# A chunked linear recurrence: state kept every 32 tokens instead of every 8, with 32x32 matmuls inside

**Trace summary.** One profiled execution on the slowest core, in us unless ns is written; L12 is line 12 of the kernel. 1 busy time (PEld: TensorE's weight loads), 2 busy tenths in 40 slices (PEclk: granted clock), 3 DMA queues, 4 the chain that ended last, 5 costly groups with the idle time before them and its releaser, 6 DMA issues.

```text
span 190.1 us, 2641 instructions; the slowest of 8 cores (173.5 to 190.1 us)
## 1 busy us (share of the span) xinstructions
PE 178.9 (94%) x792; PEld 138.4 (73%) x792; DVE 136.0 (72%) x286; ACT 104.6 (55%) x251; POOL 104.7 (55%) x114
## 2 busy tenths in 40 slices
PE   7499999999999999999999999999999976979993
PEld 7398888688888977887785496889884455877451
DVE  2585948342799443937798699979998899698361
ACT  2115278794559696815699979978420134322400
POOL 8209619783509398052995999966050358252510
PEclk9889888888888888888888888888888887688999
DMA  5999991000000096000000000003000000000011
GB/s 117 284 323 288 229 228 36 2 2 0 0 3 0 12 288 253 3 0 0 0 2 2 0 0 3 0 0 110 3 0 0 2 0 3 2 0 0 2 55 55
DMA packets 3614, 10.97 MB, mean 58 GB/s; under 512 B 656, under 2 KB 1296, under 8 KB 2832
## 3 DMA queue, kind: packets, MB, share of 16 engines
q1 hardware_dynamic: 3600, 10.80, 20.0%
HBM read 10.28 MB, written 0.52 MB: 57 GB/s over the span
## 4 chain that ended last, share of the span: by engine, by line
PE 81%; POOL 4%; DVE 4%; issue 4%; DMA 2%; ACT 2%; DVEq 0%; SPq 0%; POOLq 0%
PE pj L845 35%; PE st L884 9%; PE hs L857 9%; PE st L870 7%; PE bk L895 7%; PE pj L953 4%; POOL rstd L351 2%; DMA x_sb<-x 2%; PE st L826 2%; PE bk L913 1%; PE hs L820 1%; ACT norm L655 1%; PE bk L943 1%; POOL shift L356 1%; DVE st_bn L1133 1%
## 5 line engine op out<-in xcount | busy, mean ns | idle before, releaser
L432 POOL TENSOR_TENSOR oT<-oT,muls 128x448 f32<-128x448 f32 (+6 forms) x28 | 22.4, 800 | 17.0 <-DVE muls L1215 15.3
L423 POOL TENSOR_TENSOR prod<-rT,kd 128x512 f32<-128x512 f32 (+6 forms) x28 | 24.3, 881 | 9.3 <-ACT kd L603 6.7
L1224 DVE TENSOR_TENSOR_SCAN states<-wscan,states 128x544 f32<-128x544 f32 x16 | 21.7, 1377 | 5.3 <-ACT states L640 5.2
L603 ACT ACTIVATE kd<-kT,wpow 128x16 f32<-128x16 f32 (+5 forms) x96 | 24.0, 333 | 2.4 <-POOL prod L423 2.3
L857 PE MATMUL hs<-prod,cc 128*128 128x512 f32 (+1 forms) x40 | 21.8, 649 | 0.2 <-DVE muls L1215 0.2
L351 POOL TENSOR_TENSOR rstd<-var,mhalf 128x1 f32<-128x1 f32 x14 | 9.6, 689 | 20.6 <-DVE var L1142 20.4
L870 PEld LDWEIGHTS st<-vexp,bdk 128*128 128x128 f32 x128 | 18.5, 223 | 2.8 <-issue 2.6
L884 PEld LDWEIGHTS st<-states,bdr 128*128 128x128 f32 x128 | 18.5, 221 | 2.7 <-issue 2.4
L1168 DVE SCALAR_TENSOR_TENSOR mix_sb<-xx,par,xnT 128x256 f32<-128x256 f32 x32 | 15.6, 550 | 5.9 <-PE pj L845 5.8
L870 PE MATMUL st<-vexp,bdk 128*128 128x128 f32 x128 | 18.7, 309 | 0.0
L884 PE MATMUL st<-states,bdr 128*128 128x128 f32 x128 | 18.7, 305 | 0.0
(11 more groups left out here) (130 smaller groups left out, 309.3 us busy)
## 6 DMA issues: line engine op xcount, KB each, us to landing
x_sb<-x SPq DMA_DIRECT2D x4, 256.0 KB, 6.3
w_r<-wrT SPq DMA_DIRECT2D x1, 1024.0 KB, 8.0
w_k<-wkT SPq DMA_DIRECT2D x1, 1024.0 KB, 11.3
w_v<-wvT SPq DMA_DIRECT2D x1, 1024.0 KB, 13.7
w_g<-wgT SPq DMA_DIRECT2D x1, 1024.0 KB, 19.4
w_r<-baseT SPq DMA_DIRECT2D x1, 1024.0 KB, 6.9
w_o<-woT SPq DMA_DIRECT2D x1, 1024.0 KB, 10.3
vctx<-ctxT SPq DMA_DIRECT2D x2, 512.0 KB, 7.4
```

Of the source, the lines that this page charges most:

```text
L423: ins = tt(tile(prod[:, k % RING, a:z], L - d), chunks(rT[:, at(n)])[:, :, d:L], src, ALU.mult)
L432: tt(o[:, :, d:L], o[:, :, d:L], tile(muls[:, mul_ring(n, j) % RING, a:z], L - d), ALU.add).then_inc(added, 1)
L603: ins = fn(tile(kd[:, k % 2, a + c * w:a + c * w + w], L - d), tile(kT[:, at(n), c, :], L)[:, :, 0:L - d], ACT.Copy, scale=by)
L1224: dve.tensor_tensor_scan(rows, wscan[:, c, :], rows, 0.0, ALU.mult, ALU.add).then_inc(s_ready, 1)
```

**Old kernel.**

| | before |
|---|---|
| time, median of 3 | 192.72 us |
| the profiled execution: its time / span of its slowest core | 191.87 us / 190.1 us |
| spans of cores 0 to 7 | 189.4, 189.6, 173.5, 175.6, 190.1, 189.1, 174.7, 174.1 us |
| granted TensorE clock of cores 0 to 7 | 0.839, 0.833, 1.0, 1.0, 0.829, 0.837, 0.99, 0.996 |
| busy on the slowest core: PE / PEld / DVE / ACT / POOL | 178.9 / 138.4 / 136.0 / 104.6 / 104.7 us |
| records of instructions: PE / DVE / ACT / POOL | 792 / 286 / 251 / 114 |
| share of the chain that ended last: PE / issue / POOL / DVE | 81% / 4% / 4% / 4% |

**Reference program.**

```python
# r, k, v = projections of the normalised, token-mixed x; g = sigmoid(projection)
# w = exp(-exp(time_decay)), one decay per head and channel; u = time_first
def step(S, inp):                       # S: per head, 32 x 32
    r_t, k_t, v_t = inp
    kv = k_t[..., :, None] * v_t[..., None, :]
    o = einsum('bhi,bhij->bhj', r_t, S + u[None, :, :, None] * kv)
    S = w[None, :, :, None] * S + kv
    return (S, o)
y = layernorm(o * g @ Wo.T); x = x + y
```

**Change tried.** The elementwise part now covers chunks of 4 tokens instead of 8, and the state is kept once per 32 tokens. Between the two, the products of queries and keys within a group of 32 tokens are formed by TensorE per head and group (`relate_far`: pieces of 8 tokens against earlier pieces of 8, 48 columns; `relate_near`: the second 4 of each 8 against the first 4, 16 columns), masked and gathered into a 32x32 matrix by ScalarE and VectorE (`first_pairs`, `add_pairs`), and multiplied with the values (`attend`). States are formed, scanned and read per group of 32 tokens. All these matmuls have 32x32 weights and are placed on the diagonal of the array, four heads in four corners. The states and the output of a tile share one PSUM bank (`so`). The lists of order on all engines are rewritten around this, the loads from memory are put in another order, and tables are built elsewhere. The core of the diff:

```diff
-L = 8
+L = 4
+W = 2 * L
+AHEAD = [(a, a - 1 - d) for d in range(D // W - 1) for a in range(d + 1, D // W)]
+FAR = W * len(AHEAD)
+NEAR = D // 2
+PAIRW = FAR + NEAR
...
-        st = [psum(f"st{k}", N) for k in range(BANKS)]
-        hs = [psum(f"hs{k}", N) for k in range(2)]
+        so = psum("so", N)
+        so_gs = so[:, :].rearrange("p (c j g) -> p c j g", c=KT, j=D)
+        so_t = so[:, :].rearrange("p (m t) -> p m t", t=D)
+        work = psum("work", 3 * N)
+        hs = [work[:, k * N:(k + 1) * N] for k in range(2)]
+        related = work[:, N:3 * N].rearrange("p (m x) -> p m x", x=PAIRW)
...
-            def chunk_states(n, c):
...
-                for g in range(GT):
-                    ins = pe.matmul(st4[c % BANKS][:, g], bdk[:, c * GT + g, :], vexp[:, c * GT + g], start=True, stop=True)
+            def on_diagonal(out, stationary, moving, **flags):
+                for h in range(H4):
+                    rows = slice(D * h, D * h + D)
+                    ins = pe.matmul(out[rows], stationary[rows], moving[rows], tile_position=(D * h, D * h), **flags)
+                return ins
+
+            def relate_far(n, c):
...
+                for m in range(GT * c, GT * c + GT):
+                    ins = on_diagonal(related[:, m, 0:FAR], kl[:, n % 2, 0, D * m:D * m + D], rl[:, n % 2, m, 0:FAR],
+                                      start=True, stop=True)
+
+            def relate_near(n, c):
...
+                for m in range(GT * c, GT * c + GT):
+                    ins = on_diagonal(related[:, m, FAR:PAIRW], kl[:, n % 2, 1, D * m:D * m + D],
+                                      rl[:, n % 2, m, FAR:PAIRW], start=True, stop=True)
+
+            def group_states(n, c):
...
+                after(pe, osum_ready, n)
+                for m in range(GT * c, GT * c + GT):
+                    ins = on_diagonal(so_gs[:, m // GT, :, m % GT], ktok[:, n % 2, D * m:D * m + D],
+                                      vtok[:, n % 2, D * m:D * m + D], start=True, stop=True)
+
+            def attend(n, c):
...
+                for m in range(GT * c, GT * c + GT):
+                    ins = on_diagonal(so_t[:, m], vtok[:, n % 2, D * m:D * m + D], pairs[:, n % 2, m],
+                                      start=(m == 0), stop=False)
...
             def read_states(n, c):
...
-                for g in range(GT):
-                    ins = pe.matmul(st4[c % BANKS][:, g], bdr[:, c * GT + g, :], states[n % 2][:, c, :, Q * g:Q * g + Q],
-                                    start=True, stop=True)
+                    ins = on_diagonal(so_t[:, m], before, rw[:, n % 2, D * m:D * m + D], start=False,
+                                      stop=(m == NG - 1))
...
-            def add_chunk(n, c, q):
...
-            def to_channels(n, c):
...
+            def scan_states(n):
+                after(dve, fed, n)
+                after(dve, in_full, KT * n)
...
+                dve.tensor_tensor_scan(states[:, n % 2].rearrange("p c j g -> p (c j g)"),
+                                       wscan[:, :, :, :].rearrange("p c j g -> p (c j g)"),
+                                       so[:, :], 0.0, ALU.mult, ALU.add).then_inc(s_ready, 1)
...
# the end of TensorE's list
+            output_projection(2)
+            group_states(3, 3)
+            attend(3, 0)
+            attend(3, 1)
             read_states(3, 0)
+            attend(3, 2)
             read_states(3, 1)
-            head_sums(3, 3)
-            head_sums(3, 4)
-            project("g", 1, 1, 1)
             read_states(3, 2)
+            attend(3, 3)
             read_states(3, 3)
-            output_projection(2)
-            output_projection(3)
             add_table(2)
             keep_warm(2)
             add_kn(2)
+            output_projection(3)
```

More of the change, by code:

```diff
@@ L57 @@
 _at = 0
-for _n, _w in (("ident", P), ("heads", P), ("iota_n", L + 1), ("iota_r", L), ("chunk", Q), ("expert", NE),
+for _n, _w in (("ident", P), ("heads", P), ("iota_n", D + 1), ("iota_r", D), ("chunk", D // W), ("early", D // W), ("expert", NE),
                ("carry", 1), ("before", T), ("left", T), ("steps", T)):
@@ L145, in decoder_layer @@
         muls = sb("muls", [P, RING, N])
[L146 to L151, removed]
+        kw, rw = sb("kw", [P, N]), sb("rw", [P, 2, N])
+        ktok, vtok = sb("ktok", [P, 2, N]), sb("vtok", [P, 2, N])
+        kl = sb("kl", [P, 2, 2, N])
+        rl = sb("rl", [P, 2, NG, PAIRW])
+        wfar = sb("wfar", [P, KT, FAR])
+        pairs = sb("pairs", [P, 2, NG, D])
+        states = sb("states", [P, 2, KT, D, GT])
+        carried, fed_in = sb("carried", [P, KT, D]), sb("fed_in", [P, KT, D])
+        blank = sb("blank", [P, P])
         oT = sb("oT", [P, 2, KT, P])
         growth = oT
-        warm = oiT[:, 0:P]
+        warm = blank[:, :]
         norm = sb("norm", [P, 2, C])
@@ L210, in decoder_layer @@
             "kd_ready", "prod_ready", "sum_done", "mul_done", "added"))
[L211 to L217, removed]
+        kw_ready, rw_ready, ktok_ready, vtok_ready = (
+            sem(n) for n in ("kw_ready", "rw_ready", "ktok_ready", "vtok_ready"))
+        ds_full, fed, in_full, s_ready, osum_ready, og_ready = (
+            sem(n) for n in ("ds_full", "fed", "in_full", "s_ready", "osum_ready", "og_ready"))
+        kn4_ready, rn4_ready, wfar_ready = (sem(n) for n in ("kn4_ready", "rn4_ready", "wfar_ready"))
+        carried_ready, tmp_ready, kl_ready, rl_ready, far_full, near_full, early_ready, pairs_ready, av_full = (
+            sem(n) for n in ("carried_ready", "tmp_ready", "kl_ready", "rl_ready", "far_full", "near_full",
+                             "early_ready", "pairs_ready", "av_full"))
         y_full, cen_ready, x1_ready, kn_ready, knT_full, kp_ready, ol_ready, dc_ready = (sem(n) for n in (
@@ L311, in _ @@
             load_x(0)
+            load_params()
             load_x(1)
-            load_params()
             load_constants()
             load_weight("r")
+            load_ffn_bias()
+            load_x(3)
+            load_positions()
             load_x(2)
-            load_positions()
             load_weight("k")
+            load_ctx(PREFIX)
             load_weight("v")
-            load_x(3)
+            load_wo()
+            load_lnw()
+            load_weight("g")
             load_lnb()
+            load_ctx(MAIN)
+            load_base()
             load_lora()
[L323 to L329, removed]
             store(2, 0)
@@ L408, in decayed_queries, with halves, far_keys @@
                 pool.wait_ge(proj_ready["r"], done(n))
-                after(pool, bdr_ready, n)
-                by_position(rw[:], rT[:, at(n)], wpow).then_inc(rw_ready, 1)
+                after(pool, in_full, KT * (n - 1))
+                by_position(rw[:, n % 2], rT[:, at(n)], wpow[:, :, 0:D], D).then_inc(rw_ready, 1)
+            def halves(ap, w, k):
+                return ap.rearrange("p (m two l) -> p m two l", two=2, l=w)[:, :, k]
+            def far_keys(n):
+                pool.wait_ge(tab_act, 10)
+                pool.wait_ge(proj_ready["k"], done(n))
+                after(pool, far_full, KT * (n - 1))
+                by_position(kl[:, n % 2, 0], kT[:, at(n)], wrev[:, :, D - W:D], W).then_inc(kl_ready, 1)
@@ new lines, in near_keys @@
+            def near_keys(n):
+                pool.wait_ge(tab_act, 10)
+                pool.wait_ge(zeroed, 3)
+                pool.wait_ge(proj_ready["k"], done(n))
+                after(pool, near_full, KT * (n - 1))
+                shape = [P, KT, P // W, L]
+                part = lambda ap: halves(ap, L, 0).rearrange("p (c m) l -> p c m l", c=KT)
+                tt(part(kl[:, n % 2, 1]), part(flat(kT[:, at(n)])),
+                   wrev[:, :, D - L:D].unsqueeze(2).broadcast_to(shape), ALU.mult).then_inc(kn4_ready, 1)
@@ new lines, in far_queries @@
+            def far_queries(n, d):
+                a, z = W * sum(D // W - 1 - e for e in range(d)), W * sum(D // W - 1 - e for e in range(d + 1))
+                pool.wait_ge(wfar_ready, D // W - 1)
+                pool.wait_ge(proj_ready["r"], done(n))
+                after(pool, far_full, KT * (n - 1))
+                tt(rl[:, n % 2, :, a:z].rearrange("p (c g) t -> p c g t", c=KT),
+                   grouped(flat(rT[:, at(n)]))[:, :, D - (z - a):D].rearrange("p (c g) t -> p c g t", c=KT),
+                   wfar[:, :, a:z].unsqueeze(2).broadcast_to([P, KT, GT, z - a]), ALU.mult).then_inc(rl_ready, 1)
@@ new lines, in near_queries @@
+            def near_queries(n):
+                pool.wait_ge(tab_act, 10)
+                pool.wait_ge(proj_ready["r"], done(n))
+                after(pool, near_full, KT * (n - 1))
+                for c in range(KT):
+                    ins = tt(rl[:, n % 2, GT * c:GT * c + GT, FAR:PAIRW].rearrange("p g (m l) -> p g m l", l=L),
+                             grouped(rT[:, at(n), c])[:, :, :].rearrange("p g (m two l) -> p g m two l", two=2, l=L)[
+                                 :, :, :, 1],
```

(302 more changed lines are left out.)

474 lines of the change are left out of this document (166 added, 308 removed).

**Estimate beforehand.** The prediction took TensorE's array time to bound the kernel. From 193 us it took 13 (42 removed, 29 added), added 3 for exposed waits and took 2 for the tail: 181 us, range 170 to 208.

**Outcome.** New time over old: 1.0887, so slower.

The kernel takes 210.76 us (median of 4 runs, 208.71 to 211.78) against 192.91 us before, measured again alongside it: 17.9 us slower. Executions come in a fast state and a slow one, in which some cores differ in clock; from the fast ones alone the ratio is 1.0887, 95% interval 1.0784 to 1.0989. The profiled execution took 208.71 us, its slowest core 206.8 us; this core, like that of before, ran its dense stretches at a granted clock of 0.81.

The account below looks back on a forecast made before the run.

Parts of the forecast that it names:

- That TensorE bounds the kernel here: On the slowest core TensorE is busy 19.8 to 20 of every 20 us from 60 to 140 us; VectorE and ScalarE work does not count.
- What is removed: On TensorE's chain: 34 us of 128-column state matmuls (L870, L884) and 8.4 us of per-offset head sums, together 42 us.
- What is added: 1264 matmuls of 32x32 weights, 2528 records: 21 us over 64 groups, 29 us with gaps for short loads.
- The side-by-side part: Four heads run side by side in their corners of the array, 0.33 us per group of 32 tokens.
- The 3 us for exposed waits on the single bank: One PSUM bank carries a tile's states and output, so state, scan, read and join form a serial chain: 3 us charged.
- The tail, 2 us shorter: Behind the last output projections: about 2 us less, as tile 2's output projection no longer waits beside tile 3's.
- The way to slower: Corners not side by side, about 25 ns per record: 63 us come for 42 us, ending near 210 us; chance of slower 0.33.

**Why the prediction was wrong: small matmuls cost by their number, and TensorE ran out of instructions.**

The forecast was 181 us, 170 to 208; it came out at 210.76 us, 9% slower than before.

**The main cause.** The change turns 128 matmuls of 128x128 weights into 1,264 of 32x32, each of them two records of matmul and two of load. TensorE's list grows from 1,584 matmul and load instructions to 6,096. They are brought 256 at a time. A run of small ones works off 256 in 1.7 us (13 ns per matmul record and its load), but the next 256 arrive 3.73 us after the last. That was measured alone: 1,536 such instructions behind the end of the old kernel added 15.7 us and stopped every 256. In the changed kernel, issuing only one head's matmul of every four gave 180.4 us, streaming only a quarter of the columns gave 210.9 us, and dropping 1,024 instructions at equal columns gave 196.8 us. Beside them the changed kernel takes 210.8 us and the old one 192.3. TensorE's idle time on the slowest core grew by 15.9 us (27.1 against 11.2) while that core's span grew by 16.7, and 10.3 us of it are such stops. In the trace of the changed kernel every stop over 0.5 us inside the small matmuls, on all eight cores, ends 1.3 to 1.6 us after a transfer of instructions has landed.

**That TensorE bounds the kernel here** held. VectorE's busy time fell by 34 us and ScalarE's by 58 us without a gain.

**What is removed**, 34 us of state matmuls and 8 us of head sums, held: the 128-column state matmuls are gone with their 37 us of busy time, and the head sums' busy time fell from 22.1 to 12.6 us. Together that is 47 us.

**What is added** is the step that failed. The prediction priced 160 columns per group of 32 tokens, 21 us with the four heads side by side, and added 8 us "with gaps for the many short loads": 29 us. Measured were 36.6 us of busy time of the small matmuls and 10.8 us of stops, 47.4 us in all: as much as was removed, where 13 us were to be won. With one head of four the same matmuls were busy 14.6 us and there was no such stop. The side-by-side part was right: 32 records took 0.42 us, 13 ns each, where one after another they would take 33 ns by the rate of the 128-column ones. 2,528 records at 13 ns are 33 us, near the 29 us. But when TensorE must wait for its instructions, a record costs 29 ns, and 2,528 of them would be 74 us. The kernel paid between the two, because projections of 0.26 us a record lie between the runs and let instructions catch up. Up to the end of tile 1's output projection the slowest core has 1,248 small records and, since the first of them, 120 records of projections between them, and one stop of 2.2 us; the output projections of tiles 0 and 1 ended 0.7 and 0.6 us earlier than before. Behind it come 1,280 small records with only 32 of projections, and five stops of 8.6 us. The Trainium skill ("Runtime: NRT & Kernel Launch", Instruction fetch mechanics) says that instructions are brought in blocks of 16 KB, 256 of them, and that crossing a block is mostly hidden. The trace agrees with the blocks; on the hiding it agrees only where large matmuls lie between, and the 3.73 us per block that were measured behind the end of the old kernel decide against it for small ones.

**A lower clock took more.** The four projections and the output projection are the same matmuls as before and were busy 8.3 us longer. In parts of the stretch from 120 to 160 us TensorE ran at 1.2 GHz: eight projection records took 3.71 us at a granted clock of 0.50 and 3.45 us at 0.55 instead of 2.32 us, and tile 2's output projection took 5.48 instead of 4.20, all three starting within 0.6 us of the end of a stop. The run with one head of four has such slow stretches too (0.71 from 120 to 140 us), and its four projections were busy 72.0 us against 74.5 in the changed kernel and 67.5 before, so the clock fell in part without any stop. How much of the 17.9 us each has was not separated by a run.

**The 3 us for exposed waits on the single bank** were about right: one wait of 2.3 us for the scan of tile 3. That chain is intact in the run with one head of four, at 180.4 us.

**The tail, 2 us shorter**, failed too, and mostly for another reason than missing instructions. From the end of tile 2's output projection to the end took 51.3 us instead of 43.9. The new list puts tile 3's last small matmuls behind this projection: 8.2 us, of which one stop is 1.2 us, the wait for the scan 2.3 and the matmuls themselves 4.6. It also puts tile 3's output projection behind tile 2's key matmuls (`add_kn`), so that tile 3's key matmuls start 11.5 us after tile 2's (166.6 and 178.1 us) instead of 7.4. The chain of the kernel before has them as L913:

```profile
152.08 1.36 PE bk L913 x8
...
159.47 1.35 PE bk L913 x8
```

With one head of four, where there are no such stops, it still took 53.4 us from the end of tile 2's output projection to the end. In exchange the small matmuls no longer stand in front of tile 2's output projection. No run put the old order back, so what the new order costs or saves in all stays open.

**The way to slower** named 210 us, the right time for a wrong reason: it had the corners not side by side and 25 ns in each record of itself, 63 us in all, where the small matmuls were busy 36.6 us and waited 10.8. Its own sum, 63 us for 42, gives 214 and not 210, and the stated range ended at 208, below either, though a slower outcome had a chance of 0.33. A matmul with its load does cost 29 ns in a long run, but because the instructions come late; while they are at hand it costs 13. The difference matters for a remedy: fewer instructions or large matmuls between them help, narrower ones do not.

**What to carry to other kernels.**

Count instructions before splitting matmuls into corners of the array: a float32 set of four is 16 instructions, 105 ns when they are at hand and 233 ns when they must arrive. Here 316 sets stood against 42 us removed by the forecast, 133 ns a set, so the change could pay only where they were at hand: in short runs with large matmuls between. To see which it is, look at the instruction queue's transfers and at "issue" idle inside the runs. And budget the engine that bounds the kernel alone: here the 34 and 58 us saved on two others counted for nothing.

**What the runs showed of the hardware.**

- TensorE's instructions arrive in blocks of 256, 3.73 us apart when it waits for them (14.6 ns each). The transfer itself is recorded at 16 KB in about 1 us, and TensorE goes on 1.3 to 1.6 us after it has landed.
- 32x32 matmuls in four corners, each with a load of its own, run at 13 ns a record at a granted clock of 0.81, at 9.3 to 10 ns at 1.00 and at 15 ns at 0.50. Streaming 4 to 12 columns instead of 16 to 48 made no difference to the kernel's time; with 64 columns 64 records took 1.19 us, 18.6 ns each, in the run that merged the near pairs into the far ones.
- In one execution of the old kernel cores of one die had different clocks (0.839, 0.833, 1.0, 1.0 on cores 0 to 3). With the small matmuls in, six cores of the profiled execution were at about 0.8 and two at 0.91.
